# Attention on one core: two PSUM banks for the second-pass scores and three for the first-pass scores, instead of three and two

## What was changed

Bank 2 goes from the second pass to the first. Units take banks 0 and 1 in turn; items take 6, 7 and 2 in turn. The waits follow: an item waits for the maximum three items back, not two, and a unit for the exponential two units back, not three.

```diff
-                    bank = MAXIMA + at % 2
+                    bank = (MAXIMA, MAXIMA + 1, 2)[at % 3]
...
-                    if at >= 2:
+                    if at >= 3:
...
-                        pe.wait_ge(max_done, at - 1)
+                        pe.wait_ge(max_done, at - 2)
...
-                bank = unit % 3
+                bank = unit % 2
...
-                if unit >= 3:
+                if unit >= 2:
...
-                    pe.wait_ge(p_ready, unit - 2)
+                    pe.wait_ge(p_ready, unit - 1)
...
-                nc.scalar.activation(pT[T % 2][:, h, 0:count], P[:, unit % 3, 0:count], ACT.Exp).then_inc(p_ready, 1)
+                nc.scalar.activation(pT[T % 2][:, h, 0:count], P[:, unit % 2, 0:count], ACT.Exp).then_inc(p_ready, 1)
...
-                    bank = MAXIMA + at % 2
+                    bank = (MAXIMA, MAXIMA + 1, 2)[at % 3]
```

## What the kernel has to compute

```python
causal = j <= i
local = causal & (j >= i - WINDOW)
def attend(qh, kh, vh, mask):
    scores = jnp.einsum('bhsd,bhtd->bhst', qh, kh)
    scores = jnp.where(mask, scores, NEG_INF)
    w = jax.nn.softmax(scores, axis=-1)
    return jnp.einsum('bhst,bhtd->bhsd', w, vh)
out_g = attend(q[:, :8], k[:, :8], v[:, :8], causal)
out_l = attend(q[:, 8:], k[:, 8:], v[:, 8:], local)
```

## The kernel as it stood

| | |
|---|---|
| time, median of 3 runs (lowest to highest) | 2434.64 us (2424.91 to 2435.93) |
| time of the profiled execution, and its span | 2429.45 us, 2427.4 us |
| busy over the span: TensorE, VectorE, ScalarE, GpSimd | 82%, 65%, 49%, 55% |
| 1400 to 1450 us (attention): TensorE, VectorE, ScalarE busy | 43.36, 26.45, 27.10 us of 50 |
| 1700 to 1750 us (attention): TensorE, VectorE, ScalarE busy | 45.29, 25.14, 21.68 us of 50 |

### Its profile

One profiled execution on the slowest core, in us unless ns is written; L12 is line 12 of the kernel. 1 busy time (PEld: TensorE's weight loads), 2 busy tenths in 40 slices (PEclk: granted clock), 3 DMA queues, 4 the chain that ended last, 5 costly groups with the idle time before them and its releaser, 6 DMA issues. The chain is left out here.

```text
span 2427.4 us, 29674 instructions
## 1 busy us (share of the span) xinstructions
PE 1989.8 (82%) x8682; PEld 1127.8 (46%) x8700; DVE 1581.5 (65%) x3332; ACT 1177.4 (49%) x1864; POOL 1329.2 (55%) x1222
## 2 busy tenths in 40 slices
PE   6888878797979696659965788888878959999993
PEld 2333333333334343137852243543545546888882
DVE  1889988898989898963654755555554533222485
ACT  4574838484747565437741454464453511333330
POOL 1888888897979797946731222222231157300475
PEclk9899999899989899989987899999998979999997
DMA  4322130404040504020013344424342026444573
GB/s 178 123 96 94 60 131 36 154 36 155 14 176 1 188 2 180 0 72 18 18 33 69 65 87 76 80 50 76 63 85 45 12 86 244 151 138 135 182 239 121
DMA packets 91612, 228.78 MB, mean 94 GB/s; under 512 B 20209, under 2 KB 37249, under 8 KB 82881
## 3 DMA queue, kind: packets, MB, share of 16 engines
q1 hardware_dynamic: 73216, 188.71, 23.9%
q0 software_dynamic: 13824, 37.77, 6.9%
q10 hardware_dynamic: 4416, 0.53, 0.2%
HBM read 152.11 MB, written 69.99 MB: 91 GB/s over the span
## 5 line engine op out<-in xcount | busy, mean ns | idle before, releaser
L925 POOL TENSOR_TENSOR m_dbu<-m_u,m_bc 128x512 f32<-128x512 f32 x512 | 637.2, 1274 | 4.5 <-POOL m_u L919 3.4
L704 PE MATMUL P<-m_g,ident 128*128 128x512 f32 x1024 | 517.2, 638 | 142.2 <-DVE m_g L1003 140.2
L831 ACT ACTIVATE P<-m_z,a_neg 128x512 f32<-128x512 f32 x512 | 336.3, 683 | 342.5 <-DVE m_g L1003 189.1
L704 PEld LDWEIGHTS P<-m_g,ident 128*128 128x128 f32 x1024 | 189.0, 197 | 445.1 <-DVE m_g L1003 255.5
L1828 ACT ACTIVATE a_pT<-P 128x512 f32<-128x512 f32 (+1 forms) x416 | 217.2, 562 | 222.5 <-PE P L1728 80.3
L1003 DVE TENSOR_TENSOR m_g<-P,m_bc 128x512 f32<-128x512 f32 x384 | 257.6, 671 | 13.1 <-PE P L704 13.1
L994 DVE TENSOR_TENSOR_SCAN P<-P,m_dbu 128x512 f32<-128x512 f32 x192 | 228.7, 1218 | 43.2 <-ACT P L831 27.3
L994 DVE TENSOR_TENSOR_SCAN P<-P,m_state,m_dbu 128x512 f32<-128x512 f32 x192 | 239.3, 1277 | 20.6 <-POOL m_dbu L925 12.7
L905 POOL TENSOR_TENSOR m_g<-m_h,m_bc 128x512 f32<-128x512 f32 x128 | 164.3, 1284 | 112.8 <-PE P L704 59.8
L2431 POOL DMA_INDIRECT e_late<-e_ys,r_index x96 | 97.1, 1011 | 214.5 <-DMA e_ys<-e_y 186.3
L1690 PE MATMUL P<-a_ks,a_qs 96*128 96x512 bf16 (+3 forms) x384 | 133.6, 356 | 89.5 <-DVE a_mx L2042 29.4
(11 more groups left out here) (314 smaller groups left out, 3619.6 us busy)
## 6 DMA issues: line engine op xcount, KB each, us to landing
m_bc<-bc_scratch SPq DMA_DIRECT2D x64, 1024.0 KB, 6.7
e_xin<-e_xs SPq DMA_DIRECT2D x76, 256.0 KB, 2.9
e_ys<-e_y SPq DMA_DIRECT2D x76, 256.0 KB, 2.1
e_xs<-m_blank SPq DMA_DIRECT2D x8, 1600.0 KB, 13.8
a_scratch<-a_parts SPq DMA_DIRECT2D x16, 768.0 KB, 3.4
a_qs<-a_scratch SPq DMA_DIRECT2D x96, 128.0 KB, 5.0
a_ks<-a_scratch POOLq DMA_DIRECT2D x96, 128.0 KB, 5.0
e_wts<-in_e_w SPq DMA_DIRECT2D x16, 512.0 KB, 3.7
```

The costliest lines, as they stand in the source:

```text
L704: nc.tensor.matmul(P[:, Y[dt % 2], :], ident[:, :], g[:, r, :], start=(q == 0 and r == 0), stop=(q == 3 and r == 3)).then_inc(summed, 1)
L831: nc.scalar.activation(P[:, r, :], delta[half][:, dt, :], ACT.Exp, scale=a_neg[:, dt, q * 4 + r:q * 4 + r + 1]).then_inc(dA_ready, 1)
L925: nc.gpsimd.tensor_tensor(dbu[:, r, :], du[half][:, dt, :], bc[:, q * 4 + r, :], ALU.mult).then_inc(dbu_ready, 1)
```

## A guess before measuring

The prediction took TensorE, in fixed order and waiting mostly for first-pass banks, to bound attention. 32 us removed less 13 us added gave about 19 us off 2434.6, so 2416 us, range 2396 to 2435.

## Measured

Run time went down by 1.3%.

The changed kernel takes 2399.85 us, the median of 4 runs (2398.48 to 2402.62). The kernel before, with a fourth run beside these, has 2429.91 us (2424.91 to 2435.93). The ratio is 0.9873, 95% interval 0.9852 to 0.9893: 1.3% faster, some 30 us.

What follows compares the result with a forecast made beforehand.

Steps and rivals of the forecast that it cites:

- What bounds the kernel there: In attention, TensorE in fixed order sets the tick length, mostly waiting for first-pass banks; VectorE and ScalarE little over half busy.
- The gain of a tick: In global-quad ticks, the sixth item needs only the third maximum: about 0.65 us sooner in one tick, estimated 0.5 us each.
- The number of ticks: Eight global quads with eight six-item ticks each, 64 in all, at 0.5 us each: 32 us removed.
- The cost: Units wait for later exponentials: 3 us lost in 32 local ticks, 10 us in 18 ticks without items, 13 us together.
- The strongest way to the other side: Exponentials pace ticks with few or no items, 50 times 0.56 us or 28 us: 2462 us; slower by over 0.5%: chance 0.08.
- The sum: Over the whole kernel, 32 us removed less 13 us added: about 19 us gained off 2434.6 us.

## Afterwards

### Why the forecast had the direction right and the gain too small

The main cause of the measured outcome is that in a tick of six first-pass items TensorE, which works in fixed order, no longer waits for VectorE to read the fourth item before it makes the sixth. The 56 such ticks that also hold second-pass scores fell from 388.0 to 350.1 us by the two traces; that is 37.9 us, more than the 30 us that are left net (2429.91 to 2399.85 us). The 42 of them that ran at the full granted clock (1.00) in both traces lost 0.61 us each; at that rate 56 give 34 us, and the rest of the 37.9 us lies in ticks whose clock was lowered in at least one of the traces. With narrower items put fourth, the gain of a tick at full clock fell from 0.61 to 0.36 us.

- What bounds the kernel there: the forecast said TensorE, held up mostly by first-pass banks and little by second-pass ones. This held. Its weight loads waited 130.6 us for maxima and 16.5 us for exponentials before, 58.2 and 48.1 us after. (It put VectorE and ScalarE at little over half busy; in one of the two stretches shown ScalarE was under half, 21.68 us of 50.)
- The gain of a tick: this step failed, in its size. One tick was read as 0.65 us shorter, which that tick then was to the hundredth (6.21 to 5.56 us), but it was cut to 0.5 us on average because other items are narrower and some ticks end in a wait on VectorE. At the full clock it was 0.61 us. What counts is the fourth item of a tick, and the layout always puts 512 or 384 keys there: the medians are 0.65 and 0.53 us. Nine of the 22 ticks at full clock with 384 keys won 0.76 or 0.77 us, because VectorE, too, no longer stood for a bank there. Ticks that such a wait left unhelped were few: of the 42 one won nothing, its side job waiting for VectorE's last maxima in both kernels, and one won 0.25 us.
- The number of ticks: 64 at 0.5 us made 32 us; the 56 gave 37.9 us. The first quad's eight lie in a stretch that became 3.4 us shorter, but the same stretch became 2.8 us longer when only the units' ring was shortened, so it does not show what these eight won.
- The cost: forecast at 13 us, 10 us of it in the 18 ticks without items and 3 us in those with four. This step failed in its size as well. With two banks for the units alone, and bank 2 unused, the kernel took 7 us more by medians (5 to 13 us by the interval); by its trace 5.8 us of it lie in 16 ticks without items and 1.6 us in 31 with four. At the full clock a tick without items lost 0.49 us where its units are global, and 0.26 to 0.38 us where they are local, not 0.56; a local quad's exponential is 384 wide and shorter (two took 0.87 us). The trace of the changed kernel has 9.6 and 0.6 us, close to the forecast but not for its reason: 5.3 of the 9.6 us are in four ticks whose clock was lowered in it.
- The strongest way to the other side was that the exponentials would pace all ticks with four or no items, for 28 us, and that the ticks of six would only exchange one wait for another. Ticks of four changed by 0.6 us in sum, and with the units' ring shortened alone the ticks of six at full clock changed by 0.0 us.
- The sum: by the two traces 41.3 less 10.2 us is 31 us where 32 less 13 made 19. With the clock set aside it is 34 us, or up to 38 with the first quad's stretch, less 7 us, some 27 to 30: the gain of the bank was then 2 to 6 us above the forecast and the cost 6 us below it. The forecast was also counted from 2434.64 us; with a fourth run the kernel before has 2429.91 us, so 4.7 of the 16 us between forecast and measured time were there from the start.

### What to carry to other kernels

In this kernel a bank more in a ring that an in-order engine waits on was worth about one consumer read per stretch, namely the read that drops out of the last wait ahead of the next long job (0.65 and 0.53 us by the medians), and more where the consumer, too, had stood for a bank. Find out which item that is in the layout and take its own duration, not the mean of all items. The bank taken from the other ring cost only in stretches where nothing else made the engine wait; count those apart, and weigh per-stretch changes above totals, since single stretches also differ by the clock.

### What the runs showed of the hardware that was not expected

TensorE's granted clock fell to 0.50 (1.2 of 2.4 GHz) for whole ticks, in different ticks of nearly equal programs. In the changed kernel a tick near the end of the second pass lasted 5.02 us at 0.50, and 2.82 us in the kernel before at 1.00, though in both TensorE had stood for an exponential shortly before (longest wait there 2.8 and 2.5 us). That tick was at 0.50, and 5.02 us long, in both traced kernels with three first-pass banks, and at 1.00 in all three with two (2.82 to 3.31 us), so it may belong to the change and not to chance; one trace of each cannot tell. Where a narrow item was put fourth in each tick of six, a projection behind a wait for the last maxima ran in a tick of 8.80 us at 0.81 with two first-pass banks, and of 6.78 us at 1.00 with three. Over attention the mean stayed 0.89 before and after. What tips such a tick was not settled.
